# Three small inputs of the second layer fetched at the program's begin instead of at the layer's entry

**Profiler page.** The page is one execution under the profiler, slowest core; times in us unless marked ns, Lnnn a source line. Parts: engine busy times, 40 slices in busy tenths (PEclk is TensorE's granted clock), DMA queues, the critical chain, the costliest instruction groups (busy, mean ns, idle before and its releaser), DMA issues. The chain is left out here.

```text
span 537.0 us, 7599 instructions; the slowest of 8 cores (528.5 to 537.0 us)
## 1 busy us (share of the span) xinstructions
PE 452.6 (84%) x2889; PEld 271.4 (51%) x2889; DVE 305.6 (57%) x692; ACT 248.0 (46%) x414; POOL 77.6 (14%) x53
## 2 busy tenths in 40 slices
PE   2699998999997976978385778889999699888984
PEld 0164453444444852552143455666784359654852
DVE  4888999998862656688784384415520343511013
ACT  3844595657866755539973131134440005440100
POOL 0311212231300000000130000165154000000000
PEclk9999999999999995957686895999999999999899
DMA  8854000001300887059910799742780894900000
GB/s 243 271 193 126 1 4 1 7 0 41 121 1 1 278 290 298 11 114 330 324 73 1 180 269 373 277 157 79 219 233 2 269 356 152 346 34 1 0 0 18
DMA packets 13269, 76.44 MB, mean 142 GB/s; under 512 B 4561, under 2 KB 5449, under 8 KB 8336
## 3 DMA queue, kind: packets, MB, share of 16 engines
q1 hardware_dynamic: 12398, 75.62, 43.6%
q10 hardware_dynamic: 834, 0.33, 0.3%
HBM read 75.51 MB, written 0.43 MB: 141 GB/s over the span
## 5 line engine op out<-in xcount | busy, mean ns | idle before, releaser
L814 PE MATMUL psum<-weights,l0f_ident 128*128 128x512 bf16 x225 | 54.3, 391 | 2.5 <-DVE weights L647 2.5
L118 POOL TENSOR_TENSOR row_rstd<-row_rstd,const_mhalf 112x1 f32<-112x1 f32 x12 | 6.6, 549 | 290.4 <-DVE row_rstd L126 287.7
L892 ACT ACTIVATE l0f_signs<-weights,l0f_threshold 128x1024 bf16<-128x1024 bf16 (+1 forms) x45 | 45.6, 1098 | 2.0 <-POOL weights L587 2.0
L892 ACT ACTIVATE weights<-weights,l0f_threshold 128x1024 bf16<-128x1024 bf16 x40 | 42.5, 1144 | 5.8 <-POOL weights L587 5.8
L647 DVE TENSOR_SCALAR weights<-weights 128x1024 bf16<-128x1024 bf16 (+1 forms) x115 | 41.6, 427 | 2.7 <-PE psum L814 2.2
L587 POOL TENSOR_TENSOR weights<-weights,l0f_rscale 128x1024 bf16<-128x1024 bf16 (+1 forms) x16 | 29.6, 1847 | 92.6 <-DVE weights L647 61.1
L814 PEld LDWEIGHTS psum<-weights,l0f_ident 128*128 128x128 bf16 x225 | 22.6, 101 | 31.4 <-DVE weights L647 4.1
L1992 POOL TENSOR_TENSOR weights<-weights 128x1024 f32<-128x1024 f32 x14 | 32.7, 2351 | 39.4 <-DVE l2x_shares L1970 28.0
L814 PE MATMUL psum<-l0f_steps,l0f_ident 128*128 128x512 bf16 x105 | 27.4, 403 | 5.1 <-DVE l0f_steps L647 5.1
L805 PE MATMUL psum<-l0f_signs,l0f_half_step 128*128 128x512 bf16 x85 | 22.6, 407 | 10.7 <-ACT l0f_signs L892 10.7
L582 ACT COPY weights<-psum 128x512 bf16<-128x512 bf16 x33 | 25.5, 856 | 7.5 <-PE psum L571 7.5
(11 more groups left out here) (487 smaller groups left out, 888.7 us busy)
## 6 DMA issues: line engine op xcount, KB each, us to landing
weights<-in_l2f_factors SPq DMA_DIRECT2D x8, 1024.0 KB, 11.6
weights<-in_l1f_gate SPq DMA_DIRECT2D x2, 2048.0 KB, 10.7
weights<-in_l1f_down SPq DMA_DIRECT2D x1, 4096.0 KB, 20.2
weights<-in_l2x_wo SPq DMA_DIRECT2D x1, 4096.0 KB, 33.8
weights<-in_l3a_wo SPq DMA_DIRECT2D x1, 4096.0 KB, 21.7
weights<-in_l1f_up SPq DMA_DIRECT2D x1, 3968.0 KB, 23.6
weights<-in_l0a_w SPq DMA_DIRECT2D x1, 3104.0 KB, 18.7
weights<-in_l3a_wqu SPq DMA_DIRECT2D x1, 3072.0 KB, 12.8
```

The costliest lines, as they stand in the source:

```text
L814: ins = pe.matmul(code_sum[q % 2][:, c:c + 512], ident16[:], step[made % SLOTS][:, c:c + 512], start=False, stop=last)
L892: act.activation(sign[made % SIGN_SLOTS][:, 0:width_of(q)], raw_blocks[:, blocks_of(q), :].rearrange("p k e -> p (k e)"), ACT.Sign, bias=t ...
```

**Starting point.**

- time, median of 3 runs: 537.65 us (536.64 to 538.58)
- the profiled execution's own time: 538.79 us
- its span, slowest core: 537.0 us (cores 528.5 to 537.0)
- busy: TensorE, VectorE, ScalarE, GpSimd: 84%, 57%, 46%, 14%
- read from HBM: 75.51 MB, 141 GB/s over the span

**Task.**

```python
def _L1_attn_ref(x, Wq, Wk, Wv, Wo, bo, lq1, lq2, lk1, lk2):
    ...
    att = jax.nn.softmax(att.astype(jnp.float32), axis=-1)
    lam = jnp.exp(jnp.sum(lq1 * lk1)) - jnp.exp(jnp.sum(lq2 * lk2)) + LAM_INIT
    diff = att[:, :, :H, :H] - lam * att[:, :, H:, H:]
    out = jnp.einsum('bnah,bhnd->bnad', diff, v)
    ...

def _L1_xattn_ref(Z, kv, decay, W_in, b_in, W_out, b_out, gamma, beta):
    K = jax.nn.sigmoid(decay)
    x = jnp.einsum('btd,ed->bte', kv, W_in) + b_in
    def scan_fn(s, xt):
        s = K * s + xt
        return (s, s)
    ...
    summary = jnp.mean(proj, axis=1, keepdims=True)
    y = Z + summary
    ...

x = x + _L1_attn_ref(_layernorm(x, axis=-1), ...)
x = x + _L1_xattn_ref(_layernorm(x, axis=-1), ctx_2048, ...)
x = x + _L1_ffn_ref(_layernorm(x, axis=-1), ...)
```

**Change tried.** The three fetches move from SyncE at the second layer's entry to ScalarE's queue in the program's first block, behind the late constants and on their semaphore `loaded_late`. Their tiles are now held for the whole program. The three waits on `small_in`, `decay_in` and the 80 of `loaded_late` become waits for 128 on `loaded_late`.

```diff
             form(1)
-            dve.wait_ge(g.loaded_late, 80)
+            dve.wait_ge(g.loaded_late, 128)
             scale_sums(0)
...
-    lq = L.sb("lq", [HD, 4])
+    lq, halves = g.l1_lq, g.l1_halves
     lam = L.sb("lam", [P, 4])
-    halves = L.sb("halves", [P, 2])
...
-    def sync(sp):
-        sp.dma_start(lq[:], d["l1a_l"]).then_inc(s["small_in"], 16)
-        sp.dma_start(halves[:], d["l1a_halves"]).then_inc(s["small_in"], 16)
...
-        dve.wait_ge(s["small_in"], 32)
+        dve.wait_ge(g.loaded_late, 128)
         dve.tensor_tensor(lq[:, 0:2], lq[:, 0:2], lq[:, 2:4], ALU.mult).then_inc(s["lam_mul"], 1)
...
-    decay = L.sb("decay", [1, 4])
+    decay = g.l1_decay
...
     def sync(sp):
-        sp.dma_start(decay[:, 0:1], d["l1x_decay"]).then_inc(s["decay_in"], 16)
         load(sp, g, d, "l1x_b_in")
...
     def scalar(act):
-        act.wait_ge(s["decay_in"], 16)
+        act.wait_ge(g.loaded_late, 128)
         act.activation(decay[:, 1:2], decay[:, 0:1], ACT.Exp, scale=-1.0).then_inc(s["decay_exp"], 1)
...
                 summary_sync(sp)
-                attn_sync(sp)
...
+        g.l1_decay = ctx.enter_context(nc.sbuf_tensor("l1_decay", [1, 4], F32))
+        g.l1_lq = ctx.enter_context(nc.sbuf_tensor("l1_lq", [16, 4], F32))
+        g.l1_halves = ctx.enter_context(nc.sbuf_tensor("l1_halves", [P, 2], F32))
...
                 for name in ("ones", "late", "eye8", "early", "flip"):
                     act.dma_start(held[name][:], d[f"c_{name}"]).then_inc(g.loaded_late, 16)
+                act.dma_start(g.l1_decay[:, 0:1], d["l1x_decay"]).then_inc(g.loaded_late, 16)
+                act.dma_start(g.l1_lq[:], d["l1a_l"]).then_inc(g.loaded_late, 16)
+                act.dma_start(g.l1_halves[:], d["l1a_halves"]).then_inc(g.loaded_late, 16)
```

More of the change, by code:

```diff
@@ L967, in l1_attn @@
     oT = L.sb("oT", [P, DC, S])
-    s = L.sems("stats small_in lam_mul lam_sum lam_exp var rstd xn xn_turned xnT proj wo_in turned "
+    s = L.sems("stats lam_mul lam_sum lam_exp var rstd xn xn_turned xnT proj wo_in turned "
                "scores shifted exps diff heads head_rows head_rows2 square square_sum scales o_out y x_done dve_link")
@@ L1156, in scalar @@
         tern.signs(act, 0, range(2, 4))
-    return sync, late_sync, vector, gpsimd, tensor, scalar, s
+    return late_sync, vector, gpsimd, tensor, scalar, s
 def l1_summary(nc, g, d, ctx):
@@ L1176, in l1_summary @@
     Q = P // DC
-    s = L.sems("decay_in b_out decay_exp powers weights_col back turned_back weights weighed memT mid midT spread dve_link")
+    s = L.sems("b_out decay_exp powers weights_col back turned_back weights weighed memT mid midT spread dve_link")
     g.l1_sems.update({f"summary_{key}": val for key, val in s.items()})
@@ L1586, in l1 @@
     with ExitStack() as ctx:
-        attn_sync, attn_late_sync, attn_vector, attn_gpsimd, attn_tensor, attn_scalar, attn_sems = l1_attn(nc, g, d, ctx)
+        attn_late_sync, attn_vector, attn_gpsimd, attn_tensor, attn_scalar, attn_sems = l1_attn(nc, g, d, ctx)
         summary_sync, summary_late_sync, summary_vector, summary_tensor, summary_scalar, summary_sems = l1_summary(nc, g, d, ctx)
```

**Outcome.** Run time went down by 0.58%.

| | before | after |
|---|---|---|
| time, median of 4 runs each | 538.02 us (536.64 to 538.58) | 534.49 us (534.0 to 535.73) |
| spans of the 8 cores, profiled execution | 528.5 to 537.0 us, mean 532.15 | 526.2 to 532.4 us, mean 529.13 |

The ratio is 0.9942, with a 95% interval of 0.9915 to 0.9968: 1.7 to 4.6 us are gone. The change is faster by more than 0.3%, and the time lies in the forecast range.

What follows compares the result with a forecast made beforehand. The prediction took TensorE's projections at the second layer's entry to wait on ScalarE's copy, held by decay's landing. Sum: 537.65 - 3.7 (copy) - 0.9 (clock) + 0.3 (issues) = 533.4 us, range 531.8 to 536.0.

Steps and rivals of the forecast that it cites:

- The copy starts 3.7 us earlier, since it waits only for the turned rows.: Second layer's entry: ScalarE's copy out of PSUM starts at about 204.05 instead of 207.77 us, 3.7 us earlier.
- TensorE's clock comes back earlier and gives about 0.9 us more.: Second layer's projections: some four of seven slow ones save 0.4 us each, VectorE's work passing perhaps 1 us; 0.9 us counted.
- Three more DMA issues at the start cost 0.3 us.: ScalarE, program's start: three issues of about 0.45 us may hold the first block's end by 0.5 us; 0.3 us charged.
- Everything behind moves along.: Rest of the second layer: all later loads and waits hang on its own progress and should move along; no separate size.
- VectorE's chain move up too: Second layer's entry: VectorE's work on the decay powers moves up by as much as the copy, 3.7 us; no separate term.

**Why the prediction was right, and which of its terms was mis-sized.**

The main cause is the landing of decay. A fetch of four bytes, issued when the layer began, ended the wait in front of the copy that TensorE's projections need. With all three fetches moved, the copy starts 2.8 us after the layer's entry (VectorE's first instruction in it) on all eight cores, where it took 4.3 to 6.6 us before, and the softmax maxima that follow come 2.9 us earlier (17.69 against 20.59 us after the entry). With decay alone fetched early they come at 17.8 to 18.0 us, with only the two other fetches early at 20.1 to 20.2, and with decay fetched later still, behind another 2 MB of weights, at 27.7, where the whole kernel became 1.4% slower. So the lambda columns and the halves bring 0.1 to 0.5 us at the most, no more than such marks differ by the projections' own time, whose mean over the cores was 9.2 to 9.7 us in the eight profiles.

*The copy starts 3.7 us earlier, since it waits only for the turned rows.* Right, on a core with a long wait. The forecast took it from the slowest core, where the copy moved from 6.6 to 2.8 us after the entry. On three of the eight cores decay had landed early and only 1.5 to 1.7 us was to be had; the mean is 2.8 us. As the time is that of the slowest core, the cores with the long wait count most.

*TensorE's clock comes back earlier and gives about 0.9 us more.* Mis-sized: 0.2 us, and not shown to be more than nothing. The sixteen projection matmuls took 9.68 us on average over the cores before and 9.52 us after. The forecast counted from the work that TensorE does at the layer's entry; but the granted clock was 0.50 there with either kernel, and on the core compared the projections then ran 5.70 us at the lower level before and 5.28 us after. Two cores of the changed kernel had them in 8.5 and 8.6 us, but so had single cores of kernels whose copy still waited for decay (8.5 us with only the two other fetches early, 8.6 with decay behind the gate weights). The means show no gain from an early copy either: 9.4 to 9.7 us with it, in four profiles of three kernels, and 9.2 to 9.7 without it, in four of three others. So doing away with some 4 us of idling did not bring the clock back in time for the projections.

*Three more DMA issues at the start cost 0.3 us.* The forecast took 0.45 us for each and 0.5 us for the end of the first block. They took 0.41, 0.71 and 0.63 us; ScalarE's first work behind them started 1.24 us later (6.44 against 5.20) and VectorE's first reduction 0.80 us later (6.48 against 5.68). But VectorE's next reduction waits for raw weights anyway, and the second layer begins at 200.0 us on average over the cores, against 200.2 before. With none, one, two or three such issues it began at 199.9 to 200.2 in all eight profiles. The term is nil.

*Everything behind moves along.* Right: the maxima come 3.05 us earlier from the program's begin, and the spans of the eight cores in the profiled executions average 3.02 us less (532.15 to 529.13), so nothing behind the maxima took the gain back. The forecast gain was 4.3 us (537.65 to 533.4) and the measured one 3.5 us (538.02 to 534.49). Of the 0.8 us too many, the clock term accounts for 0.7 and the copy's 3.7 us, which not every core had, for the rest; the 0.3 us charged for the start, which cost nothing, works the other way.

*The forecast saw VectorE's chain move up too, without weighing it.* With the copy put ahead of the exponential and every fetch left in place, 2.4 of the 2.9 us came back, though VectorE's first transpose of the projected heads was still held by decay until 213.4 us on a core with a late landing; in the changed kernel, on a core with the same entry, it starts at 210.0. VectorE caught up by doing its two transposes in one go.

The Trainium skill bears on why four bytes took so long: in "DMA: Bandwidth & Descriptors", section "Queues, rings and completion order", each DMA engine consumes the descriptors of one issuing queue in ring order. The trace agrees: the exponential started 3.6 to 5.9 us after the fetch's issue with one half of the gate weights issued ahead of it, and 9.1 to 12.0 us with both halves ahead.

**What to carry to other kernels.**

A small input is not cheap because it is small: here its landing followed the weights that were issued ahead of it on its queue, so fetch what a layer's first steps need long before. Another queue at the layer's entry was not tried. Look for an engine that waits for such a fetch while it holds something that others need; the wait's price is how much the held step comes later, and putting that step ahead of the wait gave back most of the same (2.4 of 2.9 us). When one such wait is gone the next may show: with decay alone fetched early, VectorE's sums waited for the mask of the halves and started 1.6 to 1.8 us later than with all three fetches moved, of which 0.1 to 0.3 us showed at the maxima. The burst of issues in the first block was free here because the work behind it waited for data anyway.

**What the runs showed of the hardware that was not expected.**

The same four bytes landed at quite different times on the eight cores of one execution: the exponential that waits for them started 3.6 to 5.9 us after the issue. The 2 MB of gate weights issued 3.85 us ahead of them tell the cores apart: on the three early cores they landed 8.6 to 8.7 us after their own issue, on the other five 9.5 to 11.1, and on every core the exponential started 0.5 to 1.5 us before they had landed in full. Which cores are early was not fixed: one core's exponential started 3.6 us after the issue in the kernel before and 7.0 us after it with only the two other fetches moved.

That spread went on into the cores' progress: the softmax maxima started between 218.0 and 223.2 us from the program's begin before, and between 217.0 and 218.8 us after. With decay alone early they lay within 1.9 us of each other, with only the two other fetches early within 5.4 and 6.0 us. So taking the fetch off the path also narrowed the cores there. Whether the slowest core, which the metric reads, gained more than the mean is open: it gained 4.6 us against 3.0 in the two profiled executions, but 3.5 us by the medians, and the slowest core lay 4.9 us above the mean in the profiled execution before and 3.3 to 4.8 us in the four after.
